# Segment attention: the results of four token blocks in one block-diagonal product, and units dealt anew to the rounds

## The diff under test

The values of a round are copied by ScalarE into a cleared tile `v_own`, in which each block's 17 columns stand beside each other and are zero on the partitions of the three other blocks. One result matmul then takes all 128 partitions of the turned probabilities (four blocks) and 68 columns, so that 16 matmuls make the results of a round in place of 128; the four partition groups of the result bank then hold four different units and no longer four blocks. The units are dealt to the rounds by `unit(g, n)`, so that each partition group holds 32 neighbouring tokens of each block in a part. The outputs of a part go into `o_first` or over the part of `kk` before it, and lie in `xn` in one stretch of 512 columns for each part, which the output projection reads in one piece. The residual addition takes four instructions in place of one, one for each block.

```diff
--- before.py
+++ after.py
@@ -457,10 +457,11 @@
             return [sb(f"{name}{j}", *shape) for j in range(2)]
         qv, kk, v_tok = sb("qv", P, ALL, S), sb("kk", P, SEGS, BLK), sb("v_tok", P, ALL, S)
         s, p, turned_p = two("s", P, UNITS, S), two("p", P, UNITS, S), two("turned_p", P, UNITS, S)
+        v_own, o_first = two("v_own", P, UNITS, 4, DH + 1), sb("o_first", P, SEGS, PART)
         top, inv, o_tok = two("top", P, UNITS), two("inv", P, UNITS), two("o_tok", P, UNITS, S)
-        (block, product_ready, taken_act, taken_dve, v_turned, v_ones, o_cleared, scores_ready, masked, topped, centred,
+        (block, product_ready, taken_act, taken_dve, v_turned, v_ones, v_cleared, v_placed, o_cleared, scores_ready, masked, topped, centred,
          exped, turned, out_ready, inverted, normed, kept, moved0, moved1, moved2, moved3, y_made, y_taken) = mem.enter_context(
-            phase(core, "product_ready", "taken_act", "taken_dve", "v_turned", "v_ones", "o_cleared", "scores_ready",
+            phase(core, "product_ready", "taken_act", "taken_dve", "v_turned", "v_ones", "v_cleared", "v_placed", "o_cleared", "scores_ready",
                   "masked", "topped", "centred", "exped", "turned", "out_ready", "inverted", "normed", "kept",
                   "moved0", "moved1", "moved2", "moved3", "y_made", "y_taken"))
         moved = [moved0, moved1, moved2, moved3]
@@ -480,6 +481,18 @@
         def by_unit(tile, g):
 
             return tile[:, :, 2 * UNITS * g:2 * UNITS * (g + 1)].rearrange("p s (u t) -> p u s t", t=2)
+
+        def unit(g, n):
+
+            return g // 4 * 64 + n // 4 * 16 + g % 4 * 4 + n % 4
+
+        def of_round(tile, g):
+
+            return tile.rearrange("p (q a r n) s -> p q a r n s", q=PARTS, a=4, r=4)[:, g // 4, :, g % 4, :, :]
+
+        def o_part(part):
+
+            return o_first[:, :, :] if part == 0 else kk[:, :, (part - 1) * PART:part * PART]
 
         def units(g):
             return slice(g * UNITS, (g + 1) * UNITS)
@@ -505,6 +518,7 @@
         def _(pool):
             for j in range(2):
                 nc.gpsimd.memset(o_tok[j][:, :, DH:S], 0.0).then_inc(o_cleared, 1)
+                nc.gpsimd.memset(v_own[j][:, :, :, :], 0.0).then_inc(v_cleared, 1)
             for h in range(4):
                 pool.wait_ge(v_turned, START + 4 * (h + 1))
                 nc.gpsimd.memset(v_tok[:, 64 * h:64 * h + 64, DH - 1:DH], 1.0).then_inc(v_ones, 1)
@@ -515,13 +529,12 @@
             for part in range(PARTS):
                 sp.wait_ge(kept, START + (part + 1) * ROUNDS // PARTS)
                 for c in range(KC):
-                    for t in range(NB):
-                        at = slice(part * PART, (part + 1) * PART)
-                        to = slice(t * BLK + part * PART, t * BLK + (part + 1) * PART)
-                        sp.dma_start(xn[:, c, to], kk[group(t, DH), 8 * c:8 * c + 8, at])\
+                    for a in range(4):
+                        to = slice(part * BLK + a * PART, part * BLK + (a + 1) * PART)
+                        sp.dma_start(xn[:, c, to], o_part(part)[group(a, DH), 8 * c:8 * c + 8, :])\
                           .then_inc(moved[part], 16)
             for part in range(PARTS):
-                sp.wait_ge(moved[part], START + 16 * KC * NB)
+                sp.wait_ge(moved[part], START + 16 * KC * 4)
 
         @block.tensor
         def _(pe):
@@ -539,7 +552,7 @@
                 if g >= 2:
                     pe.wait_ge(masked, START + g - 1)
                 for n in range(UNITS):
-                    u = g * UNITS + n
+                    u = unit(g, n)
                     for t in range(NB):
                         ins = pe.matmul(banks[group(t), g % 2, n * S:(n + 1) * S], qv[group(t, DH), u, :],
                                         of_unit(kk[group(t, DH)], u), start=True, stop=True)
@@ -547,26 +560,25 @@
 
             def result(g):
                 pe.wait_ge(turned, START + g + 1)
-                pe.wait_ge(v_ones, START + g // 4 + 1)
+                pe.wait_ge(v_placed, START + 4 * (g + 1))
                 if g >= 2:
                     pe.wait_ge(normed, START + g - 1)
-                for n in range(UNITS):
-                    u = g * UNITS + n
-                    for t in range(NB):
-                        ins = pe.matmul(banks[group(t), 2 + g % 2, n * (DH + 1):(n + 1) * (DH + 1)],
-                                        turned_p[g % 2][group(t), n, :], v_tok[group(t), u, DH - 1:S], start=True,
-                                        stop=True)
+                for slot in range(4):
+                    for a in range(4):
+                        n = 4 * a + slot
+                        ins = pe.matmul(banks[group(a), 2 + g % 2, slot * 4 * (DH + 1):(slot + 1) * 4 * (DH + 1)],
+                                        turned_p[g % 2][:, n, :], v_own[g % 2][:, n, :, :].rearrange("p t f -> p (t f)"),
+                                        start=True, stop=True)
                 ins.then_inc(out_ready, 1)
 
             def output(part):
 
-                pe.wait_ge(moved[part], START + 16 * KC * NB)
+                pe.wait_ge(moved[part], START + 16 * KC * 4)
                 for m in range(KC):
                     if part >= 2:
-                        pe.wait_ge(y_taken, START + KC * (part - 2) + m + 1)
+                        pe.wait_ge(y_taken, START + NB * (KC * (part - 2) + m + 1))
                     for c in range(KC):
-                        x = xn[:, c, :].rearrange("p (t n) -> p t n", t=NB)[:, :, part * PART:(part + 1) * PART]
-                        ins = pe.matmul(y_bank(part, m), wo[:, c, m * P:(m + 1) * P], x, start=(c == 0),
+                        ins = pe.matmul(y_bank(part, m), wo[:, c, m * P:(m + 1) * P], xn[:, c, blk(part)], start=(c == 0),
                                         stop=(c == KC - 1))
                     ins.then_inc(y_made, 1)
 
@@ -592,10 +604,22 @@
                     act.wait_ge(turned, START + g - 1)
                 nc.scalar.activation(p[g % 2][:, :, :], s[g % 2][:, :, :], ACT.Exp, scale=scale).then_inc(exped, 1)
 
+            def place(g):
+                act.wait_ge(v_ones, START + g // 4 + 1)
+                act.wait_ge(v_cleared, START + 2)
+                if g >= 2:
+                    act.wait_ge(out_ready, START + g - 1)
+                for t in range(NB):
+                    nc.scalar.copy(v_own[g % 2][group(t), :, t, :].rearrange("p (a n) f -> p a n f", a=4),
+                                   of_round(v_tok[group(t), :, DH - 1:S], g)).then_inc(v_placed, 1)
+
             for n in range(0, 2 * SEGS, 2):
                 take(act, taken_act, 0, n)
+            place(0)
             for g in range(ROUNDS):
                 exps(g)
+                if g + 1 < ROUNDS:
+                    place(g + 1)
 
         @block.vector
         def _(dve):
@@ -627,18 +651,21 @@
                 got = banks[:, 2 + g % 2, 0:UNITS * (DH + 1)].rearrange("p (u f) -> p u f", f=DH + 1)
                 nc.vector.reciprocal(inv[g % 2][:, :], got[:, :, 0]).then_inc(inverted, 1)
                 dve.wait_ge(inverted, START + g + 1)
-                nc.vector.tensor_tensor(o_tok[g % 2][:, :, 0:DH], got[:, :, 1:DH + 1], bcast(inv[g % 2][:, :], DH, 2),
+                nc.vector.tensor_tensor(o_tok[g % 2][:, :, 0:DH].rearrange("p (t n) f -> p n t f", t=NB),
+                                        got[:, :, 1:DH + 1].rearrange("p (n t) f -> p n t f", t=NB),
+                                        bcast(inv[g % 2][:, :].rearrange("p (n t) -> p n t", t=NB), DH, 3),
                                         ALU.mult).then_inc(normed, 1)
                 dve.wait_ge(normed, START + g + 1)
-                nc.vector.transpose(by_unit(kk, g), o_tok[g % 2][:, :, :]).then_inc(kept, 1)
+                nc.vector.transpose(by_unit(o_part(g // 4), g % 4), o_tok[g % 2][:, :, :]).then_inc(kept, 1)
 
             def output(part):
                 for m in range(KC):
                     dve.wait_ge(y_made, START + KC * part + m + 1)
-                    to = out[:, m, :].rearrange("p (t n) -> p t n", t=NB)[:, :, part * PART:(part + 1) * PART]
-                    nc.vector.scalar_tensor_tensor(out=to, in0=y_bank(part, m).rearrange("p (t n) -> p t n", t=NB),
-                                                   scalar=bo[:, m:m + 1], in1=to, op0=ALU.add, op1=ALU.add)\
-                      .then_inc(y_taken, 1)
+                    for t in range(NB):
+                        to = out[:, m, t * BLK + part * PART:t * BLK + (part + 1) * PART].rearrange("p (a w) -> p a w", w=8)
+                        got = y_bank(part, m).rearrange("p (a t w) -> p a t w", t=NB, w=8)[:, :, t, :]
+                        nc.vector.scalar_tensor_tensor(out=to, in0=got, scalar=bo[:, m:m + 1], in1=to, op0=ALU.add,
+                                                       op1=ALU.add).then_inc(y_taken, 1)
 
             for n in range(1, 2 * SEGS, 2):
                 take(dve, taken_dve, 1, n)
```

## The program it belongs to

```python
x = x + _L0_xattn_ref(...)
x = x + _L0_attn_ref(_layernorm(x, axis=-1), L0_attn_W_qkv, L0_attn_b_qkv, L0_attn_W_out, L0_attn_b_out)   # x: (64, 32, 256)
...
def _L0_attn_ref(inputs, W_qkv, b_qkv, W_out, b_out):
    B, S, E = (4, 512, 256)
    HIDDEN = 256
    HEADS = 16
    Bv, Sv, Ev = inputs.shape
    x = inputs @ W_qkv + b_qkv
    x = x.reshape(Bv, HEADS, Sv, -1)
    q, k, v = jnp.split(x, 3, axis=-1)
    scale = (2 * HIDDEN) ** (-0.5)
    qk = jnp.einsum('bhse,bhte->bhst', q, k) * scale
    mask = jnp.triu(jnp.full((Sv, Sv), -jnp.inf, dtype=qk.dtype), k=1)
    attn = jax.nn.softmax(qk + mask, axis=-1)
    sa = jnp.einsum('bhst,bhte->bhse', attn, v).reshape(Bv, Sv, -1)
    return sa @ W_out + b_out
```

## The kernel as it stood

| | before |
| --- | --- |
| median of 3 runs, us | 3485.16 (3482.83 to 3487.09) |
| profiled execution: its own time, us | 3492.1 |
| span of the profiled execution, us | 3490.3 |
| mean granted TensorE clock | 0.915 |
| TensorE matmul busy | 2994.0 us (86%) |
| VectorE busy | 1995.8 us (57%) |
| ScalarE busy | 1304.5 us (37%) |
| instructions | 95237 |
| score matmuls of the changed function, first and last start | 807.6 to 919.3 us |
| result matmuls of the changed function, first and last start | 815.5 to 931.3 us |

### Profiler output for the unedited kernel

How to read it: one execution, slowest core, us unless ns; L and a number is a source line. 1 busy time by engine, 2 the same in 40 slices (tenths; PEclk the granted TensorE clock), 3 DMA queues, 4 the chain that set the end, 5 groups by cost and what they waited for, 6 DMA issues and landing times. The chain is left out here.

```text
span 3490.3 us, 95237 instructions
## 1 busy us (share of the span) xinstructions
PE 2994.0 (86%) x38563; PEld 2120.9 (61%) x38563; DVE 1995.8 (57%) x3663; ACT 1304.5 (37%) x2453; POOL 464.7 (13%) x736
## 2 busy tenths in 40 slices
PE   6779998986679998899986858798988989987999
PEld 3357774434467785777755436463565547775887
DVE  3556665845455554788855568653343455545665
ACT  2446663121144452555534330140252334423333
POOL 2223330010000000333313330000000000000000
PEclk8889999986789999999997979898999889998999
DMA  2021112300111110211100003240000520002342
GB/s 73 2 69 52 52 52 98 109 29 10 21 65 46 48 36 24 65 45 45 45 16 3 14 5 106 70 150 0 10 25 10 184 90 1 2 1 67 115 128 96
DMA packets 125855, 181.42 MB, mean 52 GB/s; under 512 B 19666, under 2 KB 94738, under 8 KB 121490
## 3 DMA queue, kind: packets, MB, share of 16 engines
q1 hardware_dynamic: 125620, 178.02, 16.7%
HBM read 171.21 MB, written 4.68 MB: 50 GB/s over the span
## 5 line engine op out<-in xcount | busy, mean ns | idle before, releaser
L117 PE MATMUL banks<-x_high,w_high 128*128 128x512 f32 x800 | 320.5, 401 | 39.0 <-DVEq L2032 12.9
L272 POOL TENSOR_TENSOR diag<-sb_ident,rstd 128x512 f32<-128x512 f32 x68 | 70.8, 1041 | 1930.7 <-DVE rstd L309 1930.7
L117 PE MATMUL banks<-x_low,w_high 128*128 128x512 f32 x800 | 316.2, 395 | 0.0
L117 PE MATMUL banks<-x_high,w_low 128*128 128x512 f32 x800 | 315.9, 395 | 0.0
L108 DVE TENSOR_TENSOR h_low<-h,h_high 128x512 fp32r<-128x512 f32 x232 | 159.7, 692 | 187.4 <-ACT h L1958 109.4
L232 ACT ACTIVATE sq<-cen 128x1024 f32<-128x1024 f32 x68 | 71.9, 1057 | 429.4 <-DVE cen L279 429.4
L117 PEld LDWEIGHTS banks<-x_high,w_high 128*128 128x128 f32 x800 | 152.8, 191 | 89.7 <-issue 18.2
L117 PE MATMUL banks<-ctx_high,w_high 128*128 128x258 f32 x512 | 159.0, 311 | 36.3 <-DVE pt L1404 18.2
L117 PEld LDWEIGHTS banks<-x_high,w_low 128*128 128x128 f32 x800 | 152.7, 191 | 33.3
L117 PEld LDWEIGHTS banks<-x_low,w_high 128*128 128x128 f32 x800 | 153.1, 191 | 29.1
L1256 PE MATMUL banks<-sb_ident,p 128*128 128x128 f32 x1024 | 140.4, 281 | 32.8 <-DVE k_t L1365 17.5
(11 more groups left out here) (448 smaller groups left out, 7164.1 us busy)
## 6 DMA issues: line engine op xcount, KB each, us to landing
ctx<-in_ctx_t SPq DMA_DIRECT2D x128, 257.0 KB, 2.7
rows<-in_ctx SPq DMA_DIRECT2D x32, 1024.0 KB
gate<-scratch_gates SPq DMA_DIRECT2D x36, 512.0 KB, 4.0
gate<-scratch_gates SPq DMA_DIRECT2D x16, 1024.0 KB
w<-in_L_ffn_Wgu SPq DMA_DIRECT2D x36, 256.0 KB, 2.7
w<-in_L_ffn_w SPq DMA_DIRECT2D x16, 512.0 KB, 5.1
q<-in_L_ffn_up_weights SPq DMA_DIRECT2D x7, 1024.0 KB, 4.7
q<-in_L_ffn_down_weights SPq DMA_DIRECT2D x7, 1024.0 KB, 4.8
```

The lines of the kernel that those rows point to most:

```text
L117: ins = pe.matmul(to, w, x, start=(n == 0), stop=(n == last))
L272: nc.gpsimd.tensor_tensor(diag[:, t % 2, :, :], bcast(core.ident[:, :], 4), bcast(rstd[:, 4 * t:4 * t + 4], P, 2), ALU.mult).then_inc(diag ...
```

## Expected

TensorE's instruction supply was taken to bound the attention rounds, with VectorE about equal after the change. Savings of 33 + 3 − 2 = 34 us off 3485 gave 3452 us, 8 in 10 between 3440 and 3465.

## On the chip

New time over old: 0.9895, so faster.

| | before | after |
| --- | --- | --- |
| median, us | 3483.99 (3476.39 to 3487.09, 4 runs) | 3447.89 (3441.95 to 3451.22, 4 runs) |
| ratio, 95% interval | | 0.9895 (0.988 to 0.991) |
| profiled execution, us / its span, us | 3492.1 / 3490.3 | 3451.22 / 3449.2 |
| TensorE matmul passes / all instructions | 38563 / 95237 | 37027 / 92273 |
| instruction queue: packets, MB | 180, 2.95 | 168, 2.75 |

The account below looks back on a forecast made before the run.

Parts of the forecast that it names:

- TensorE runs out of instructions: Segment attention's sixteen rounds: two stops a round, each after 128 matmuls (256 instructions), about 2.1 us, put down to issue.
- VectorE's work at 4.0 us a round: Segment attention rounds: VectorE has some 4.0 us of work, holding a round about equally with instructions at 4.3 us.
- 288 instructions a round: Changed attention round: 112 of 128 result matmuls go, so 288 of 512 TensorE instructions stay.
- the 4.25 us that it used: Changed attention round: time that 288 TensorE instructions need at 14.8 ns each.
- allowance for the hand-over between the engines: Attention rounds: hand-over between instructions and VectorE, 4.3 and 4.0 us of work, brings a round to 4.8 us.
- twelve rounds at 2.75 us: Rounds not already hiding their stops behind the output projection: 2.75 us saved in each of twelve, 33 us.
- 3 us for the last two rounds: Last two attention rounds, without scores: their shorter results save 3 us more.
- given back by the residual additions: Residual additions split in four: may cost 2 us back.
- the forecast 0.5: Last two attention rounds: results of 1.9 us shrink to about 0.5 us.
- The four copies a round: ScalarE in attention rounds: four copies of 272 elements at 503 ns, about 2.0 us a round, off the path.
- The strongest case against the forecast: Copies set ScalarE's pace at over 7.6 us a round, kernel 3495 us; chance given for slower 0.03.

## Review

### Why the prediction was right

**The main cause.** TensorE's instructions set the length of a round before, and the change takes them away. It brings a round from 256 matmul passes to 160 (512 instructions to 320 with their weight loads). Rounds ahead of the first output projection went from 7.52 to 4.38 us, the attention from 139.6 to 102.2 us, the kernel from 3484.0 to 3447.9 us. With passes of one column added, so that a round had 512 instructions again while everything else of the change stayed, the attention took 139.7 us; with the one product taken apart into four, 140.5 us; with nothing of the change but half of the old result passes left out, 115.8 us.

**The limit was read from the right rows.** The prediction said that TensorE runs out of instructions, because both of its stretches in a round stopped after 128 passes, for about 2.1 us (1.5 to 2.1 us ahead of the first output projection), with no engine named. In all three kernels with 512 instructions a round (the one before, the one with the wide product taken apart into four, the one with one-column passes of the same shape) the stops came on average every 3.7 to 3.8 us, and after the change still every 3.60 us. So what stays nearly the same is the time for 256 instructions, not the length of a stop: in the kernel with one-column passes TensorE worked longer between stops, and the stops shrank to 1.0 to 1.4 us. The instruction queue moved 180 packets before and 168 after, 12 fewer for 3,072 fewer TensorE instructions, that is one for each 256. The packets lie in step with the stops: from 822.70 to 871.57 us in the kernel before there are 13 stretches between stops and 13 packets of 16 KB, one in each, which landed 1.2 to 2.3 us before TensorE went on; from 822.89 to 847.80 us in the kernel after there are 7 stretches and 7 packets. In the changed kernel with half of its score matmuls, where no stop was left, the packets lie 4.2 to 6.1 us apart (826.7 to 847.4 us). So they come one in 3.6 to 3.8 us on average where TensorE runs dry, and further apart where it needs them less. That a stop ends because its packet has arrived is inferred from this; no record of the trace names the packet as what ended the wait. The Trainium skill, "Runtime: NRT & Kernel Launch", section "Instruction fetch mechanics", has the refill in blocks of 256 instructions and calls the cost of crossing a block mostly hidden. The block agrees with this trace. That it is hidden holds here for long matmuls, of which 512 passes of 512 columns ahead of the rounds ran 55.1 us without a stop, and not for short ones: in the seven rounds of the kernel before each block of them cost a stop of 1.5 to 2.1 us.

**What is next, VectorE, was right too.** The prediction put VectorE's work at 4.0 us a round and expected instructions and VectorE to hold the round about equally. After the change the seven rounds took 4.38 us each, and two rounds behind the first output projection, in which TensorE met no stop, took 3.98 us. With half of the score matmuls left out as well, rounds took 3.99 us, with VectorE busy for 26.93 of 27.90 us: a further cut of instructions has only 0.4 us a round left to win until VectorE has less to do.

**Terms that were mis-sized, and partly cancelled.** The prediction took the 128 result passes of the trace for the matmuls of the code, and the 16 matmuls of the changed code for 16 passes, so 288 instructions a round; a written f32 matmul is two passes, and 320 stay. At the measured 3.60 us for 256 these are 4.5 us, above the 4.25 us that it used. Its allowance for the hand-over between the engines was too large in turn: 4.8 us a round were forecast, 4.38 us measured, no more than the longer of the two limits alone. (The seven rounds begin just behind a stop, so they hold 8 stops for the 8.75 blocks of 256 instructions that they use up, and can so stay under 4.5 us.) It then counted twelve rounds at 2.75 us, 33 us; measured were seven at 3.14 us, 22.0 us, and 12.7 us in the six from the first output projection on, of which the two undisturbed ones (14.59 to 7.97 us) gave 6.6 us and those beside an output projection about 1.5 us each. Together 34.7 us. The end of the attention gave 3.0 us net, where 3 us for the last two rounds were forecast and 2 us were to be given back by the residual additions. The last two runs of results shrank from 1.9 us to 1.13 us each and not to the forecast 0.5, so 1.5 us; 1.8 us more came off between the last mask and the first of them. The additions did cost: two additions of 512 columns had taken 1.37 us in the midst of the rounds, the eight that replace them 2.12 us. With a base too small by 32 instructions and an allowance too large, the total of 34 us forecast for 36.1 us measured is near in part by luck.

**What was off the path stayed off it.** The four copies a round were put at 2.0 us on ScalarE from an activation of 257 elements (503 ns); they took 426 ns each, 1.7 us a round, and ScalarE waited 39.6 us ahead of them for earlier results. The strongest case against the forecast, copies that become the pace, did not come about. Reading the output projection's operand in one stretch of 512 columns changed little: its 32 passes were busy for 23.1 us before and 22.4 us after.

### To carry to other kernels

Where a stretch of short matmuls shows idle time of TensorE that is put down to issue, count passes from stop to stop: if the stops come at a fixed count, the price is per instruction, and it is paid in full for a matmul of one column. Then one wide product over zeros, with four times the multiplications of the narrow ones that it replaces (16 x 128 x 32 x 68 to 64 x 32 x 32 x 17 here), can be the cheaper one, and copies on an idle engine are a fair price for it. Take counts from the trace and not from the code, and read the next limit (here VectorE, 4.0 us a round) before the gain is worked out, since it ends there.

### What the runs showed of the hardware

One-column passes over 32 rows set between wide passes over 128 rows cost far more than the same kind of passes over 128 rows. Sixteen turns between the two shapes took 0.67 us each, some 48 ns a pass, and a round 13 us; with 96 one-column passes of the wide shape a round took 7.4 us. The Trainium skill, "TensorEngine Tiling (Array Packing)", section "Key Properties", says that a change of tiling mode drains TensorE; the turns of 0.67 us agree, though shape and number of passes were changed together here.

Instructions are fetched ahead while TensorE is slow: behind an output projection of 5.7 us the changed kernel ran 241 passes (128 + 32 + 81) before its next stop, not 128, and the kernel before 241 as well (128 + 113). A longer slow stretch hardly gave more: behind 55.1 us of 512-column passes the kernel before ran 253 score passes and then stopped for 2.04 us.
